# A decoder layer with experts: order of one queue, a written-out drain, and bulk loads moved

**Profile.** How to read it: one execution, slowest core, us unless ns; L and a number is a source line. 1 busy time by engine, 2 the same in 40 slices (tenths; PEclk the granted TensorE clock), 3 DMA queues, 4 the chain that set the end, 5 groups by cost and what they waited for, 6 DMA issues and landing times. The chain is left out here.

```text
span 475.9 us, 16433 instructions
## 1 busy us (share of the span) xinstructions
PE 429.2 (90%) x5558; PEld 321.0 (67%) x5559; DVE 314.4 (66%) x768; ACT 297.5 (63%) x683; POOL 297.4 (62%) x510
## 2 busy tenths in 40 slices
PE   6977999998899999799999969899999999999990
PEld 4534565555556565455655547789999999999990
DVE  6566889988898988689999952148444434454550
ACT  5666688877778887588888853233222356766650
POOL 6464677867768776577777733325988855444442
PEclk9899899999999999899999996679999999999995
DMA  3234435464544656444444340000222244551000
GB/s 79 44 66 66 77 68 92 86 128 62 97 75 68 112 94 110 72 71 78 76 62 77 58 91 2 1 0 30 73 78 76 79 108 126 143 142 46 31 28 6
DMA packets 176656, 34.25 MB, mean 72 GB/s; under 512 B 147395, under 2 KB 175046, under 8 KB 176592
## 3 DMA queue, kind: packets, MB, share of 16 engines
q1 hardware_dynamic: 162080, 19.58, 26.2%
q10 hardware_dynamic: 11648, 7.47, 5.8%
q0 software_dynamic: 2864, 6.36, 3.8%
HBM read 19.87 MB, written 15.48 MB: 74 GB/s over the span
## 5 line engine op out<-in xcount | busy, mean ns | idle before, releaser
L1050 DVE TENSOR_TENSOR gT<-gT,psum 128x384 f32<-128x384 f32 x66 | 36.6, 554 | 68.2 <-ACT gT L862 38.0
L424 POOL TENSOR_TENSOR k_s<-pT,hmask_sb 128x1024 f32<-128x1024 f32 x32 | 60.9, 1902 | 5.1 <-ACT pT L814 5.1
L394 POOL TENSOR_SCALAR xn_s<-rows_all,mv 128x128 f32<-128x128 f32 x32 | 19.4, 607 | 70.4 <-DVE mv L944 45.9
L862 ACT ACTIVATE gT<-psum 128x384 f32<-128x384 f32 x70 | 34.1, 488 | 46.3 <-PE psum L666 39.7
L485 POOL DMA_INDIRECT out<-yrow,token x38 | 37.0, 973 | 39.0 <-DVE yrow L1165 34.9
L680 PE MATMUL psum<-wdn_sb,gT 128*128 (+1 forms) x420 | 58.7, 276 | 1.0 <-DVE yrow L1165 0.6
L666 PE MATMUL psum<-fhT,wtile 128*128 128x128 f32 x456 | 57.1, 275 | 0.0
L680 PEld LDWEIGHTS psum<-wdn_sb,gT 128*128 128x128 f32 x420 | 52.6, 192 | 2.0 <-issue 1.4
L666 PEld LDWEIGHTS psum<-fhT,wtile 128*128 128x128 f32 x456 | 53.9, 192 | 0.0
L770 ACT COPY prT_x<-psum 128x512 f32<-128x512 f32 x64 | 34.7, 589 | 26.7 <-PE psum L535 26.7
L666 PE MATMUL psum<-hT_all,wup_sb 128*128 (+1 forms) x384 | 49.3, 280 | 0.0
(11 more groups left out here) (149 smaller groups left out, 898.2 us busy)
## 6 DMA issues: line engine op xcount, KB each, us to landing
sorted_rows<-nowhere_row SPq DMA_DIRECT2D x38, 130.0 KB, 3.4
ring<-sorted_rows SPq DMA_DIRECT2D x30, 130.0 KB
wup_sb<-in_wup ACTq DMA_DIRECT2D x16, 176.0 KB, 2.7
ring<-in_ctxv SPq DMA_DIRECT2D x64, 32.0 KB, 3.7
attention_out<-on_s SPq DMA_DIRECT2D x64, 32.0 KB, 3.1
orow<-attention_out SPq DMA_DIRECT2D x32, 64.0 KB
rows_all<-in_x ACTq DMA_DIRECT2D x6, 256.0 KB, 4.2
cross_keys<-in_ctxk ACTq DMA_DIRECT2D x6, 256.0 KB, 3.8
```

The costliest lines, as they stand in the source:

```text
L424: nc.gpsimd.tensor_tensor(k_s[:], pT[:].rearrange("p (b k) -> p b k", b=NB).unsqueeze(2).broadcast_to([P, NB, HG, S]), hmask_sb[:, 0:HG].u ...
L1050: nc.vector.tensor_tensor(g, g, ps_up[p][:, 0:CH * P], ALU.mult).then_inc(sem("f_g"), 1)
```

**Starting point.**

- time, median of 3 runs: 480.3 us
- the profiled execution's own time: 477.73 us
- its span: 475.9 us
- busy: TensorE matmul: 429.2 us (90%)
- busy: TensorE weight load: 321.0 us (67%)
- busy: VectorE, ScalarE, GpSimd: 314.4, 297.5, 297.4 us
- mean granted TensorE clock: 0.954
- moved by DMA: 34.25 MB in 176656 packets

**Computes.**

```python
x = x + attn(layernorm(x))                 # q = k = v = x Wv + bv, 16 heads, softmax, then Wo, bo
x = x + cross(layernorm(x), ctx, ctx)      # no weights: queries are x, keys and values the context
h = layernorm(x)
probs = sigmoid(clip(h @ router_w.T + routing_bias, -50, 50))
p, sel = top_k(probs, 1)                   # 7 experts, one for each token
total = clip(0.5 + p + 1e-8, 0.5, 2.0)
x = x + 0.5 / total * swiglu(h, shared) + p * swiglu(h, expert[sel]) / total    # width 352
```

**Change tried.**

- On SyncE's queue, each step now issues: store of the output, cross-attention values, load of the output back, keys, fill. Before it was: store, keys, load back, values, fill.
- The fill during the steps writes the first half of each table row; the second half is written by four transfers behind the last step, and the 7 routed experts' weights by ten more behind those, on SyncE's queue. The shared expert's weights stay on ScalarE's queue, in steps 26 to 30. The first shared matmul waits for the shared weights alone, the routed experts for theirs; the scatter still waits for the whole fill.
- `x` and the packed keys come in pieces of 128 KB (256 KB before).
- The steps from 34 on are written out for TensorE and ScalarE, with the routing matmuls in halves between the attention's operations, and `turn_back` of the last unit ahead of batch 5 of the rows.
- At the start: the bias row is loaded earlier with a semaphore of its own, memory-set work of step 1 goes from VectorE to ScalarE, and GpSimd's normalisation of step 1 comes before its keys.

```diff
@@ SyncE
+            load(sp, bvall_sb[:], bv.partition_broadcast(P), "l_bv")
             load(sp, x_all[:, 2:8, :], xv[:, 2:8, :], "l_x1")
             load(sp, bo_sb[:], bo.partition_broadcast(P), "l_second")
-            load(sp, bvall_sb[:], bv.partition_broadcast(P), "l_second")
...
-                if t < U:
-                    keys(t // CHUNK, t % CHUNK, 0)
-                    keys(t // CHUNK, t % CHUNK, 1)
+                if 0 <= t - 2 < U:
+                    if t == 2:
+                        sp.wait_ge(sem("vx_ready"), 2)
+                    cross_values(t - 2)
                 if live("out"):
                     sp.wait_ge(sem("s_out"), 16 * NB * at(u["out"]))
                     if u["out"] >= 2:
                         sp.wait_ge(sem("s_oT"), at(u["out"]) - 2)
                     load(sp, orow[u["out"] % 2][:], o_rows[u["out"], :, :], f"w_rows{u['out'] % 2}")
...
+                if t < U:
+                    keys(t // CHUNK, t % CHUNK, 0)
+                    keys(t // CHUNK, t % CHUNK, 1)
+                for tile in prefill_of_step(t):
+                    load(sp, hs_tiles[:, tile, 0:HALF], nowhere_row[:, 0:HALF], "prefilled")
...
-                for tile in prefill_of_step(t):
-                    load(sp, hs_tiles[:, tile, :], nowhere_row[:, :], "prefilled")
...
             phase_a(body)
+            load(sp, tri_sb[:], tri, "l_router")
+            for first, last in ((0, 10), (10, 20), (20, 30), (30, SLOTS)):
+                load(sp, hs_tiles[:, first:last, HALF:ROW],
+                     nowhere_row[:, HALF:ROW].unsqueeze(1).broadcast_to([P, last - first, HALF]), "prefilled")
+            for e in range(E):
+                load(sp, wup_sb[:, e, :], wup[:, e, :], "l_w")
+            for c in range(CH):
+                down_weights(sp, c, slice(0, E), "l_w")
@@ GpSimd
+                if t == 1:
+                    pool.wait_ge(sem("px_rs"), px_turn(t))
+                    pool.wait_ge(sem("px_mean"), px_turn(t))
+                    normed("p", t, u["norm"], xn["p"][:], "p_xT")
...
-            pool.wait_ge(sem("prefilled"), 16 * SLOTS)
...
             pool.wait_ge(sem("placed"), 3)
+            pool.wait_ge(sem("prefilled"), 16 * (SLOTS + 4))
@@ TensorE
-            phase_a(body)
-            for n in batches_of(LAST_HT - 1):
-                route(n)
-            for n in batches_of(LAST_HT):
+            phase_a(body, last=LAST_FULL)
+            query(U - 2)
+            turn_back("x", U - 4)
+            route(0, 0)
+            cross_scores(U - 2)
+            cross_weighed(U - 3)
+            route(0, 1)
+            route(1, 0)
+            turn_rows(2)
+            turn_output(U - 1)
+            route(1, 1)
+            project(U - 1)
+            turn_rows(3)
+            turn("x", U - 2, 0)
+            turn("x", U - 2, 1)
+            query(U - 1)
+            turn_back("x", U - 3)
+            route(2, 0)
+            cross_scores(U - 1)
+            cross_weighed(U - 2)
+            route(2, 1)
+            turn_rows(4)
+            route(3, 0)
+            route(3, 1)
+            turn("x", U - 1, 0)
+            turn("x", U - 1, 1)
+            turn_back("x", U - 2)
+            route(4, 0)
+            cross_weighed(U - 1)
+            route(4, 1)
+            turn_back("x", U - 1)
+            for n in range(5, 8):
                 turn_rows(n)
                 route(n)
-
-            pe.wait_ge(sem("l_w"), 16 * (2 * NE + 4 * CH))
+            turn_rows(8)
+            turn_rows(9)
+            route(8)
+            route(9)
+
+            pe.wait_ge(sem("l_shared"), 16 * (2 + CH))
...
             pe.wait_ge(sem("experts"), 1)
+            pe.wait_ge(sem("l_w"), 16 * (E + CH))
@@ ScalarE
-                if t in (2, 6, 10, 14, 18, 22):
-                    load(act, x_all[:, t + 6:t + 10, :], xv[:, t + 6:t + 10, :], f"l_x{t + 6}")
...
+                x_steps, k_steps = (6, 7, 8, 9, 10, 15, 16, 17, 18, 23, 24, 25), (2, 3, 4, 5, 11, 12, 13, 14, 19, 20, 21, 22)
+                if t in x_steps:
+                    first = RING + 2 * x_steps.index(t)
+                    load(act, x_all[:, first:first + 2, :], xv[:, first:first + 2, :], f"l_x{first // 4 * 4}")
...
-                if 9 <= t < 9 + 2 * NE:
-                    e, half = (t - 9) // 2, slice(I * ((t - 9) % 2), I * ((t - 9) % 2 + 1))
-                    load(act, wup_sb[:, e, half], wup[:, e, half], "l_w")
...
+                if t in (26, 27):
+                    half = slice(I * (t - 26), I * (t - 25))
+                    load(act, wup_sb[:, E, half], wup[:, E, half], "l_shared")
+                if t in (28, 29, 30):
+                    down_weights(act, t - 28, slice(E, NE), "l_shared")
```

More of the change, by code:

```diff
@@ L174, in build, with down_weights @@
         load = lambda eng, dst, src, name: eng.dma_start(dst, src).then_inc(sem(name), 16)
+        def down_weights(eng, c, experts, name):
+            rows = slice(0 if c < CH - 1 else P - LAST, P)
+            load(eng, wdn_sb[rows, experts, c, :], wdn[experts, c * P:min((c + 1) * P, I), :].rearrange("e i c -> i e c"), name)
         sums_of = lambda v, h2: v[S * h2:S * (h2 + 1), :].rearrange("p (a s e) -> p a s e", s=2, e=2 * DK)[
@@ L200, in build, with phase_a @@
         HT_BATCHES = [range(4 * n, 4 * n + 4) for n in range(7)] + [range(28, 30), range(30, 31), range(31, 32)]
[L201 to L210, removed]
+        FIRST_HT = 33
+        LAST_FULL = U + LAG["soft_s"]
+        def phase_a(body, first=0, last=U + LAST_LAG):
+            for t in range(first, last):
                 u = {k: t - d for k, d in LAG.items()}
@@ L289, in keys @@
                     sp.wait_ge(sem("x_sc"), CHUNK * (c - 1))
-                    sp.wait_ge(sem(f"k_packed{c // 2}"), 16 * NB)
+                    sp.wait_ge(sem(f"k_packed{c // 2}"), 16 * NB * 2)
                 cross_keys(c, (2 * q + half,))
@@ L306, in body @@
                     load(sp, orow[u["out"] % 2][:], o_rows[u["out"], :, :], f"w_rows{u['out'] % 2}")
[L307 to L311, removed]
+                if t < U:
[3 more added lines that the diff above has]
+                    load(sp, hs_tiles[:, tile, 0:HALF], nowhere_row[:, 0:HALF], "prefilled")
+                if t == U - 4:
                     load(sp, rb_sb[:], rb.partition_broadcast(P), "l_router")
-                if t == U - 5:
+                if t == U - 3:
                     load(sp, small_sb[:], small.partition_broadcast(P), "l_router")
-                if t == U - 3:
+                if t == U - 2:
                     load(sp, tok_sb[:], tokens, "l_router")
-                if t == U - 2:
-                    load(sp, tri_sb[:], tri, "l_router")
-                for tile in prefill_of_step(t):
-                    load(sp, hs_tiles[:, tile, :], nowhere_row[:, :], "prefilled")
             def prefill_of_step(t):
-                first = min(max(t - 3, 0), U - 3) + 3 * min(max(t - U, 0), 3)
-                last = min(max(t - 2, 0), U - 3) + 3 * min(max(t + 1 - U, 0), 3)
+                first, last = [min(max(s - 3, 0), U - 3) + min(max(s - 14, 0), SLOTS - U + 3) for s in (t, t + 1)]
                 return range(first, last)
@@ L347, in _ @@
                     load(sp, hs_all[:, i * 2 + (SPLIT + 2 + k), :], hs_tiles[:, i * 2 + (SPLIT + 2 + k), :], f"c_row{k}")
-        N_FIRST, N_SECOND, N_ROUTER = 16 * 4, 16 * 4, 16 * 4
+        N_FIRST, N_SECOND, N_ROUTER = 16 * 4, 16 * 3, 16 * 4
         V_UNIT = 16 * 2
@@ L429, in body @@
                     pool.wait_ge(sem("px_mean"), px_turn(t))
-                if live("norm"):
+                if live("norm") and t != 1:
                     normed("p", t, u["norm"], xn["p"][:], "p_xT")
@@ L567, in turn_rows, with route, query, cross_scores @@
                 last.then_inc(sem("r_hT"), 1)
-            def route(n):
+            def route(n, half=None):
                 pe.wait_ge(sem("r_hTall"), n + 1)
-                for unit in HT_BATCHES[n]:
+                for unit in HT_BATCHES[n] if half is None else HT_BATCHES[n][2 * half:2 * half + 2]:
                     nc.tensor.matmul(ps_r[:, unit, :], hT_all[:, unit, :], rw_sb[:], start=True, stop=True).then_inc(sem("r_r"), 1)
+            def query(u):
+                pe.wait_ge(sem("s_xn"), at(u))
+                nc.tensor.transpose(ps_qT, xn["s"][:], id_sb[:]).then_inc(sem("s_qT"), 1)
+            def cross_scores(u):
+                if u % CHUNK == 0:
+                    pe.wait_ge(sem(f"l_kx{u // CHUNK % 2}"), keys_landed(u // CHUNK))
+                pe.wait_ge(sem("x_q"), at(u))
+                scores("x", u, qT, kx[:, u % RING, :, :, :])
+            def cross_weighed(u):
+                pe.wait_ge(sem(f"l_vx{u % RING}"), V_UNIT * (u // RING + 1))
+                weigh("x", u, 0, vx[:, u % RING, :])
+                weigh("x", u, 1, vx[:, u % RING, :])
+            def turn_output(u):
+                pe.wait_ge(sem(f"w_rows{u % 2}"), 16 * (u // 2 + 1))
+                if u == 0:
+                    pe.wait_ge(sem("obias"), 1)
```

(100 more changed lines are left out.)

1 line of the change is left out of this document (removed).

**Outcome.** The kernel now needs 4.1% less time.

The changed kernel took 461.5 us (median of 4 runs, 460.4 to 462.7) against 481.1 us before; the ratio is 0.9585, with a 95% interval of 0.9511 to 0.9659. Its profiled execution has a span of 459.7 us, 16.2 us under that of before (475.9); the profiled execution of the kernel before was 3.4 us faster than that kernel's median, so the profiles show less than the 19.6 us between the medians. Ratios leave out executions over 1.5% above the fastest of their kernel, so they need not be the quotients of the medians given.

What follows compares the result with a forecast made beforehand. The prediction took TensorE to lead the steady steps, busy 45.71 of 50 us. Its terms, 5 + 5 + 1 = 11 us off 480.3, gave 469 us, range 460 to 479, with chance 0.75 of faster.

Steps and rivals of the forecast that it cites:

- 5 us for the steady steps: Steady steps: 5 of the 7.1 us that output transposes waited on the matmul row for the load back would be won.
- 5 for the drain: Drain, 35.7 us long: routing matmuls fill holes and turning back the last unit no longer waits behind rows, 5 us.
- 1 for the start: Ramp, 10 to 20 us, with 2.25 us of idle TensorE: earlier bias rows and normalisation bring 1 us.
- the bulk transfers leaving the steps: Steady steps: weights and half the table fill moved out, counted together with the queue order in the 5 us.
- Its ceiling: Steady steps: TensorE is busy 45.71 of 50 us, so only 4.3 us of those 50 can be won.
- the filled holes: Drain: the written-out routing matmuls fill holes of TensorE, part of the 5 us there.
- The wait for the last output: Drain: 2.30 us of waiting for the last output, within the 35.7 us before the first shared matmul.
- The forecast's other half about the moved transfers: Weights and fill, moved to where DMA stood at 0.01, need an estimated 37 us and arrive before scatter and experts ask.
- The way in which it could have been slower: Late keys, fill delaying the scatter by 5 us, and the gain half lost give 488 us; chance of slower 0.08.
- Late keys: Steady steps: keys issued behind the output's wait land late and stall every fourth step by about 1 us.

**Why the prediction was right in its direction and too small in its size.**

The forecast was 469 us within 460 to 479; it came to 461.5, inside the range and near its lower end. It summed 5 us for the steady steps, 5 for the drain and 1 for the start, 11 in all; 19.6 came. In the two profiles of the changed kernel, against the one of the kernel before, the steps from unit 4 to 31 gave 6.9 and 10.3 us, the drain behind them 7.9 and 6.9, the start up to unit 4 gave 4.6 and 3.6, and 3.1 and 5.2 were lost behind the first shared matmul.

**Main cause: the order of SyncE's queue.** The forecast named the round trip of the attention output through memory as what the change shortens in the steps, with the load back standing behind the keys, and named the bulk transfers leaving the steps beside it. The runs put it on the order: put into the kernel before by itself, with all the bulk still in the steps, the new order took it to 472.8 us (ratio 0.982, so some 9 us, 4 to 14 by the interval) and the 27 steady steps from 221.9 to 213.4 us. Undone by itself in the changed kernel, it cost 7.4 us (468.9 against 461.5; the ratios are 0.9743 and 0.9585, with intervals that just do not meet). What it takes away is the long round trips: the longest, from the first store to the landed load for units 4 to 31, fell from 9.1 to 6.9 us with the order alone, while the median stayed (5.9 and 6.0); with the old order in the changed kernel it was 8.0 us instead of 6.5.

**The term that was mis-sized** is the 5 us for the steps, taken as most of TensorE's 7.1 us of waits for that load. In the whole change the waits did fall by about that, from 7.1 to 1.3 us. But a late load cost more than its wait: behind waits of 1.04 and 2.84 us TensorE's granted clock fell from 1.00 to 0.50, and these steps ran 2.8 and 4.3 us over the 7.63 us of a quiet step with the same matmuls. With the order alone the waits fell by 4.6 us and the steps by 8.5, of which 3.1 us is less busy time for the same 3482 matmuls. The forecast counted the waits at their face value. Its ceiling, 4.3 us idle in 50, left the clock out too, since matmuls at half the clock count as busy; the gain did not come near that ceiling.

**The drain: 5 us forecast, about 6 found, and for a reason that the forecast had only in part.** Written out and added to the kernel before with the new order, it cut the stretch from the last unit's projection to the first shared matmul from 48.1 to 42.0 us. The medians fell from 472.8 to 466.0 us, though the intervals of the ratios overlap (0.9716 to 0.9924 and 0.9622 to 0.9794). Put back alone in the changed kernel, the old drain cost 8.3 us by the medians (469.8 against 461.5), but its profile shows only 2.8 to 3.8 us in the drain. The reordering worked as forecast: the last unit's attention no longer stands behind batches of rows and ended 10 us sooner, with 4 us of rows moved behind it. But the filled holes are the smaller part: of the 6.1 us, 1.9 us is less idle time and 4.2 us is less busy time for the same matmuls, as the mean granted clock rose from 0.78 to 0.84 (it still ends at 0.50). That the clock stays up longer since the holes are filled is argued from this, not tested. The wait for the last output was 2.30 us before and still 1.27 us with the new queue order alone; it was gone once the drain was written out too.

**The moved transfers: no term of their own in the forecast; about 4 us by the medians, not clear of noise.** With all loads at their old places and the rest of the change kept, the kernel took 465.3 us instead of 461.4. These were timed in different jobs, and the intervals of their ratios overlap (0.9576 to 0.98 and 0.9503 to 0.9617). In the profiles 1.8 us of it is the first load back, most of which is that it was issued 1.2 us later; matmul-row waits for the later ones between 40 and 260 us were 4.3 against 1.4 us. The Trainium skill, DMA: Bandwidth & Descriptors, Issuing engines are not separate DMA queues, says that transfers started by different engines run on the same 16 DMA engines and interleave. The longer waits with 256 KB pieces on another queue fit this, but no run isolates it. With the weights and the whole fill back in the steps among the new 128 KB pieces, the kernel took 475.2 us; 9 us of that loss lie in four steps in which three transfers fell to ScalarE. The forecast's other half about the moved transfers held: fill and weights ran through the drain at 284 GB/s and were over before 300 us, and the scatter was released by VectorE 15.0 us behind the first shared matmul, as before (14.8).

**The start: 1 us forecast, not settled.** With the old start the changed kernel took 464.8 us against 461.4 beside it, with overlapping intervals (0.9587 to 0.9747 and 0.9503 to 0.9617), while the profiles of the two stand at 37.9 and 37.7 us at unit 4 and take the same 211.7 us for the steps after it.

**The way in which it could have been slower did not happen.** Late keys would show as score matmuls waiting for a transfer; in the changed kernel from 40 to 260 us no score matmul waits for one. What the forecast did not see is the time lost behind the first shared matmul (166.1 and 168.1 us to the end in the two profiles, instead of 162.9). No part of the change was found to cause it, and it lies in different places: in the first profile the shared expert's loop is as long as before (66.7 us) and the routed experts behind it take 99.3 us instead of 96.4; in the second the loop takes 71.3 us and the rest 96.8. The kernel before with the new queue order alone also lost 6.4 us there.

**What to carry to other kernels.**

A round trip through memory inside a step should stand ahead of every prefetch on its queue; look at what was issued between its store and its load. Price a wait of TensorE by the length of the step that holds it, against a quiet step, since the clock after the wait can cost as much as the wait (here a wait of 1.04 us lengthened its step by 2.8 us). Where a stretch becomes shorter, compare idle and busy time of the same instructions: here the clock was a third of one gain and two thirds of another. In a drain, let each engine's list follow the attention's last chain, and put what is independent into its holes and behind it.

**What the runs showed of the hardware that was not expected.**

- Issuing a transfer takes time of the engine that issues it, and that time is not fixed. A 128 KB piece of the down weights took ScalarE 0.38 to 0.55 us to issue in the kernel before. As the third transfer of a step it took 1.33 to 2.08 us, and the next eviction came behind 2.0 to 2.8 us without work; the kernel with such steps took 475.2 us. Why the issue became longer is open. The Trainium skill, DMA: Bandwidth & Descriptors, Issuing engines are not separate DMA queues, calls the time to initiate "usually small relative to the DMA itself". The kernel before agrees, with a median of 4.4 us from issue to landing for these pieces; in the crowded steps the issue was up to half of it (4.1 us in that kernel).
- The new small pieces of `x` bring a race of their own (a matter of this kernel rather than of the chip). One piece, issued at 181.04 us for the next step, let VectorE wait 2.29 us in the first profile of the changed kernel, and that step and the next took 10.3 and 9.1 us; in the second profile of the same kernel no wait for `x` is over 0.8 us, and the steps from unit 4 to 31 take 211.6 instead of 215.0 us.

```profile
185.15 0.29 DVE L1029 BATCH_NORM_STATS2 st_p<-rows_all 128x6 f32<-128x128 f32 x1 [2.29 <-DMA rows_all<-in_x]
```

- The shared expert's loop has two paces. The same 42 us of it in the two profiles of the changed kernel (first, then second) hold 378 and 348 matmuls at a granted clock of 1.00. From its first to its last matmul with the up weights the loop took 66.6 us in the kernel before and 66.7 us in the first profile of the changed kernel, but 71.3 us in the second, and 71.0 to 72.3 us in all experiments. So two executions of one kernel can differ in it, it belongs to no single edit, and profiles are better compared up to this loop; its cause is open.

```profile
313.00:355.00 42.00, 42.00 (x378) 42.00 (x378) 17.17 (x43) 10.29 (x21) 37.53 (x54) 1.00 0.21 75
```

```profile
313.00:355.00 42.00, 40.98 (x348) 39.31 (x348) 15.52 (x38) 9.18 (x19) 37.53 (x55) 1.00 0.21 76
```
